# A sine-attention block on one core: SyncE's load credit first, two sines of one unit side by side, and VectorE's norms, transposes and biases between the sigmoids

### What does this kernel compute?

```python
# x: (16, 512, 128); 16 heads of 8; FREQS = [31, 37, 41, 43, 47]; temp, alpha (16, 5), phi (16, 5)
def attn(x):
    q, k, v = heads(x @ Wq.T + bq), heads(x @ Wk.T + bk), heads(x @ Wv.T + bv)
    sim = einsum('bhid,bhjd->bhij', q, k) / sqrt(8) / (abs(temperature) + 0.1)
    scores = sum(alpha[:, f] * sin(2 * pi * sim / freq[f] + phi[:, f]) for f in range(5))
    w = sigmoid(scores)
    w = w / (sum(w, -1) + 1e-10)
    out = merge(einsum('bhij,bhjd->bhid', w, v)) @ Wo.T + bo
    return layernorm(out) * gamma + beta
def ffn(x):
    return tanh(x @ weight @ aux_weight1 @ aux_weight2 + bias)
x = x + 0.5 * ffn(layernorm(x))
x = x + attn(layernorm(x))
x = x + 0.5 * ffn(layernorm(x))
```

### Which lines change?

- SyncE gives the credit on `b_ld` as its first act; before, it did so behind the loads of the second pair. The second part of the first row's query image is written after the load issued at `next_pair(i, 1)`.
- The order of the sines in a half starts each pair with two sines of one unit, then two of the other, then alternates; the first addition of a unit reads the sine just before (`m - 1`, was `m - 2`).
- x's statistics, norm and transposes for the next row but one move from the start of a row's first half to the end of the row before; the transposes of x1, the keys' and queries' biases and the split are placed between the halves' sines, with TensorE's transposes there ahead of the last attention products of the half, into bank A. Several copies on VectorE take another `m`.
- In the setup, some PSUM copies, constants and the first keys' and queries' biases go from VectorE to ScalarE; gamma, beta and the value bias get a semaphore of their own (`s_gb`); GpSimd writes the first row's key image only after the second pair's loads have landed.
- The loops over rows end one row earlier, with that row written out, because the last row to be prepared has no successor.

The diff, cut to its core:

```diff
@@ order of the sines
-            return [(2 * pair + a, f) for pair in range(UNITS // 2) for f in range(NF) for a in range(2)]
+            head = [(0, 0), (0, 1), (1, 0), (1, 1)] + [(a, f) for f in range(2, NF) for a in range(2)]
+            return [(2 * pair + a, f) for pair in range(UNITS // 2) for a, f in head]
...
-            return added(m + 2 if order()[m][1] == 0 else m)
+            return added(m + 1 if order()[m][1] == 0 else m)
@@ SyncE
+            for slot in range(2):
+                sp.sem_inc(b_ld[slot], PAIR_DMAS * 16)
             sp.dma_start(px[0], x[0].rearrange("(p t) d -> p t d", t=TC)).then_inc(f_x[0], 16)
...
             first_pair_queries(1)
-            for slot in range(2):
-                sp.sem_inc(b_ld[slot], PAIR_DMAS * 16)
-            for part in range(HALVES):
-                write_queries(0, part)
+            write_queries(0, 0)
...
                 next_pair(i, 1)
+                if first:
+                    write_queries(0, 1)
@@ TensorE
-            X_T_FROM, X_FF_FROM, V1_FROM, OUT_FROM = (set_of(m * BLOCKS) for m in (6, 15, 18, 33))
-            X1_T_FROM, X2_T_FROM, V0_FROM = (set_of(m * BLOCKS) for m in (4, 12, 16))
-            X2_FF_FROM, KEYS_FROM, QUERIES_FROM = (set_of(m * BLOCKS) for m in (20, 27, 35))
+            X_FF_FROM, V1_FROM, OUT_FROM = (set_of(m * BLOCKS) for m in (15, 18, 33))
+            X2_T_FROM, V0_FROM = (set_of(m * BLOCKS) for m in (9, 16))
+            X2_FF_FROM, KEYS_FROM = (set_of(m * BLOCKS) for m in (20, 30))
...
+                    if half == 1 and further:
+                        pe.wait_ge(b_xk, b + FIRST + 1)
+                        for part in range(2):
+                            project(BK_A, 0, part, hTa, b_qps)
                     pe.wait_ge(b_v, b * HALVES + half + 1)
...
                     for t in range(TC):
                         pe.wait_ge(b_sig, b * UNITS_ROW + half * UNITS + G + t)
                         attend(half, 0, t)
+                    if half == 0 and further:
+                        pe.wait_ge(a_n2, b + 1)
+                        pe.wait_ge(b_v, b * HALVES + 2)
+                        if not first:
+                            pe.wait_ge(c_z, b)
+                        x1_transposed()
+                    if half == 1 and more:
+                        pe.wait_ge(a_n1, b + 2)
+                        pe.wait_ge(b_xq, b + FIRST + 1)
+                        for t in range(TC):
+                            x_transposed(BK_A, t)
                     pe.wait_ge(b_sig, b * UNITS_ROW + (half + 1) * UNITS)
                     for t in range(TC if end else TC - 1):
                         attend(half, 1, t)
@@ GpSimd
+            pool.wait_ge(b_first, FIRST_DMAS * 16)
             for part in range(HALVES):
                 first_image_keys(part)
...
                     write_image(b + 1, 1)
+                if more:
+                    rstd_x(b + 1)
@@ ScalarE, setup
+            act.wait_ge(s_qkps, 1)
+            act.activation(wqk[:, :, :], ps[:, 1, 0:2 * P].rearrange("p (a n) -> p a n", a=2), ACT.Copy)
+            act.activation(wqk_x[:, :, :], ps[:, 1, 2 * P:].rearrange("p (a n) -> p a n", a=2), ACT.Copy).then_inc(s_setup, 1)
+            act.wait_ge(s_cst, 16)
+            for c in range(2):
+                act.activation(k_const[:, c, :], cst[:, C_KC0 + c:C_KC0 + c + 1].to_broadcast([P, L]), ACT.Copy).then_inc(s_staged, 1)
             first_tanh(1, 0)
+            act.wait_ge(s_wps, 5)
+            act.activation(gb_bc[:, :, :], ps[:, 5, P:3 * P].rearrange("p (a n) -> p a n", a=2), ACT.Copy)
+            for half in range(HALVES):
+                ins = act.activation(by_bank_row(bv_bc, half), by_head(ps[:, 5, 3 * P:4 * P], half), ACT.Copy)
+            ins.then_inc(s_gb, 1)
...
+            act.wait_ge(b_kps, 1)
+            act.activation(xk[:, :], ps[:, BK_B, :], ACT.Identity, bias=bqk[:, 1:2]).then_inc(b_xk, 1)
+            act.wait_ge(b_qps, 1)
+            act.activation(xq[:, :], ps[:, BK_A, :], ACT.Identity, bias=bqk[:, 0:1]).then_inc(b_xq, 1)
@@ VectorE
-                        before = sins[:, (m - 2) % SINS, :]
+                        before = sins[:, (m - 1) % SINS, :]
...
-                    if m == (7 if first else 0) and further:
+                    if first and m == 7:
                         x_spread(b)
-                    if m == (10 if first else 1) and further:
+                    if first and m == 10:
                         normalise_x(b)
-                    if m == 1 and not first:
+                    if m == 3 and not first:
                         copy_pv(b - 1, 1)
...
-                    if m == (19 if first else 7) and further:
-                        copy_x_transposed(b)
+                    if first and m == 19:
+                        copy_x_transposed(b, BK_B)
...
                 def second_half(m):
 
-                    if m == 1:
-                        if not first:
-                            normalise_x2(b)
+                    if m == 0 and not first:
+                        normalise_x2(b)
+                    if m == 3:
                         copy_pv(b, 0)
-                    if m == 5 and further:
-                        copy_x1_transposed(b)
-                    if m == 14 and not first:
+                    if m == 13 and not first:
                         copy_x2_transposed(b)
                     if m == 20 and not last:
                         copy_values(b + 1, 0, BK_A)
-                    if m == 27 and further:
-                        take_keys(b + FIRST, BK_A)
 
                 add_sines(b, 0, first_half)
                 layer_norms(b, b, further, not first)
+                if further:
+                    copy_x1_transposed(b)
                 if first:
-                    split(1)
+                    split_keys(1)
+                    split_queries(1)
                 add_sines(b, 1, second_half)
                 if further:
-                    take_queries(b + FIRST)
+                    take_keys(b + FIRST, BK_A)
+                if more:
+                    x_spread(b + 1)
                 if not first:
                     make_out(b)
                 if further:
-                    split(b + FIRST)
+                    split_keys(b + FIRST)
+                if more:
+                    normalise_x(b + 1)
+                if further:
+                    take_queries(b + FIRST)
+                    split_queries(b + FIRST)
+                if more:
+                    copy_x_transposed(b + 1)
```

More of the change, by code:

```diff
@@ L215, in build @@
         s_brow = sem("bias_rows_split")
+        s_gb = sem("gamma_beta_and_value_bias_spread")
         x_kps = sem("first_pair_keys_in_psum")
@@ L348, in build @@
         FIRST_DMAS, FIRST_KEY_DMAS = 20, 12
-        KEY_STEPS = 6
+        KEY_STEPS = 4
         QUERY_IMAGE, KEY_IMAGE = 3, 6
@@ L643, in spread_tables @@
                 pe.wait_ge(s_const, N_CONST * 16)
-                nc.tensor.matmul(ps[:, 5, 0:H * NF + 1], one, misc, start=True, stop=True)
+                nc.tensor.matmul(ps[:, 6, P:P + H * NF + 1], one, misc, start=True, stop=True)
                 nc.tensor.matmul(ps[:, 5, P:P + 2 * P], one, rows[0:1, 1:3, :], start=True, stop=True)
@@ L758, in attend_last, with x_transposed, x1_transposed @@
                 attend(half, 1, TC - 1, slice(part * L // 2, (part + 1) * L // 2), part == 1)
-            X_T_FROM, X_FF_FROM, V1_FROM, OUT_FROM = (set_of(m * BLOCKS) for m in (6, 15, 18, 33))
-            X1_T_FROM, X2_T_FROM, V0_FROM = (set_of(m * BLOCKS) for m in (4, 12, 16))
-            X2_FF_FROM, KEYS_FROM, QUERIES_FROM = (set_of(m * BLOCKS) for m in (20, 27, 35))
+            X_FF_FROM, V1_FROM, OUT_FROM = (set_of(m * BLOCKS) for m in (15, 18, 33))
+            X2_T_FROM, V0_FROM = (set_of(m * BLOCKS) for m in (9, 16))
+            X2_FF_FROM, KEYS_FROM = (set_of(m * BLOCKS) for m in (20, 30))
             V0_1, H_T_1, KEYS_1, QUERIES_1, V1_1, X_T_1, X_FF_1 = (set_of(m * BLOCKS) for m in (2, 9, 14, 18, 23, 17, 28))
+            def x_transposed(bank, t):
+                mm = transpose(bank, wa, t)
+                if t == TC - 1:
+                    mm.then_inc(a_t1, 1)
+            def x1_transposed():
+                for t in range(TC):
+                    mm = transpose(BK_A, wa, t)
+                mm.then_inc(a_t2, 1)
             def heads_product(s):
@@ L788, in beside_first_half @@
             def beside_first_half(b, s, first, further):
-                x_t, x_ff, v1 = (X_T_1, X_FF_1, V1_1) if first else (X_T_FROM, X_FF_FROM, V1_FROM)
+                x_ff, v1 = (X_FF_1, V1_1) if first else (X_FF_FROM, V1_FROM)
                 if first:
@@ L813, in beside_first_half @@
                 if further:
-                    if x_t <= s < x_t + TC:
-                        if s == x_t:
+                    if first and X_T_1 <= s < X_T_1 + TC:
+                        if s == X_T_1:
+                            pe.wait_ge(f_c[1], 2)
```

(117 more changed lines are left out.)

### Where does the old version spend its time?

How to read it: one execution, slowest core, us unless ns; L and a number is a source line. 1 busy time by engine, 2 the same in 40 slices (tenths; PEclk the granted TensorE clock), 3 DMA queues, 4 the chain that set the end, 5 groups by cost and what they waited for, 6 DMA issues and landing times.

```text
span 3040.1 us, 31325 instructions
## 1 busy us (share of the span) xinstructions
PE 2140.6 (70%) x8457; PEld 1083.9 (36%) x8457; DVE 2740.4 (90%) x2402; ACT 2905.9 (96%) x2092; POOL 254.4 (8%) x371
## 2 busy tenths in 40 slices
PE   3676777777676777776777677777676777766763
PEld 2333333433333433333433333433333433333331
DVE  5999999999999999899999989989999998889884
ACT  2899999999999999999999999999999999999994
POOL 3010101000010010101000010010100100010000
PEclk7999998998999999899999989989999998999996
DMA  4464455544555544555544555544556544555320
GB/s 115 113 131 96 108 111 130 118 96 101 113 111 123 124 91 106 111 104 134 108 99 109 113 111 126 114 88 102 123 108 135 105 91 100 116 119 125 76 64 20
DMA packets 101112, 325.88 MB, mean 107 GB/s; under 512 B 38219, under 2 KB 39378, under 8 KB 78546
## 3 DMA queue, kind: packets, MB, share of 16 engines
q1 hardware_dynamic: 71938, 240.80, 32.8%
q0 software_dynamic: 28704, 84.44, 16.2%
q10 hardware_dynamic: 432, 0.20, 0.0%
HBM read 216.22 MB, written 103.55 MB: 105 GB/s over the span
## 4 chain that ended last, share of the span: by engine, by line
ACT 55%; issue 23%; DVE 15%; PE 5%; SPq 1%; ACTq 1%; DMA 1%; DVEq 0%; POOL 0%; POOLq 0%
ACT sins L1075 39%; DVE acc L1457 14%; ACT acc L1084 12%; PE ps L742 2%; PE ps L750 2%; ACT L1084 1%; ACT L1075 1%; SPq L466 1%; ACTq L1073 1%; ACT hc L1090 0%; ACT wa L1097 0%; DMA kt<-k_image 0%; DVE v_s L1314 0%; ACTq L1072 0%; PE ps L664 0%
## 5 line engine op out<-in xcount | busy, mean ns | idle before, releaser
L1075 ACT ACTIVATE sins<-ps 128x1536 f32<-128x1536 f32 (+1 forms) x1728 | 2313.2, 1495 | 38.9 <-DVE acc L1457 28.6
L742 PE MATMUL ps<-qt,kt 128*128 128x512 f32 x5120 | 1676.7, 437 | 566.8 <-ACT sins L1075 513.9
L1457 DVE SCALAR_TENSOR_TENSOR acc<-acc,ratio,sins 128x2048 f32<-128x2048 f32 x768 | 1753.3, 2346 | 0.0
L742 PEld LDWEIGHTS ps<-qt,kt 128*128 128x128 f32 x5120 | 846.9, 192 | 1295.8 <-ACT sins L1075 1153.1
L1457 DVE SCALAR_TENSOR_TENSOR acc<-sins,ratio 128x2048 f32<-128x2048 f32 x256 | 591.5, 2341 | 51.0 <-ACT sins L1075 51.0
L750 PE MATMUL ps<-acc,v_s 128*32 128x512 f32 x2296 | 330.9, 681 | 290.6 <-ACT acc L1084 290.2
L1084 ACT ACTIVATE acc<-acc,alpha_s 128x2048 f32<-128x2048 f32 x256 | 490.9, 1991 | 0.4
L750 PEld LDWEIGHTS ps<-acc,v_s 128*32 128x32 f32 x2296 | 55.8, 118 | 547.5 <-ACT acc L1084 431.8
L984 POOL DMA_DIRECT2D q_image<-q_hi x60 | 34.7, 579 | 1383.8 <-DMA kt<-k_image 1331.9
L987 POOL DMA_DIRECT2D k_image<-k_sp x180 | 100.3, 565 | 3.9 <-issue 3.9
L1007 POOL TENSOR_TENSOR rs<-var,mhalf 128x8 f32<-128x8 f32 x17 | 28.2, 1659 | 734.5 <-DVE var L1145 734.5
(11 more groups left out here) (145 smaller groups left out, 740.3 us busy)
## 6 DMA issues: line engine op xcount, KB each, us to landing
qt<-q_image SPq DMA_DIRECT2D x504, 320.0 KB, 5.9
q_image<-q_hi POOLq DMA_DIRECT2D x60, 640.0 KB, 12.2
kt<-k_image SPq DMA_DIRECT2D x252, 128.0 KB, 6.8
k_image<-k_sp POOLq DMA_DIRECT2D x192, 128.0 KB, 15.6
q_image<-q_lo POOLq DMA_DIRECT2D x30, 640.0 KB, 13.1
oT_scratch<-o_sb SPq DMA_DIRECT2D x256, 16.0 KB
hc<-oT_scratch SPq DMA_DIRECT2D x16, 256.0 KB, 2.7
xc<-x_scratch SPq DMA_DIRECT2D x16, 256.0 KB, 2.8
```

Source lines behind the costliest of these rows:

```text
L742: mm = nc.tensor.matmul(ps[:, (s % SETS) * BANKS_SET + i, :], kt[:, slot, a, P * kb:P * (kb + 1)], qt[:, slot, f, :], start=True, stop=True)
L1075: act.activation(ring[:, at:at + hi - lo, :], ps[:, bank:bank + hi - lo, :], ACT.Sin, scale=-TWO_PI_DOWN).then_inc(b_sin, 1)
L1457: ins = nc.vector.scalar_tensor_tensor(out=acc[:, unit, :], in0=before, scalar=ratio[:, h, f - 1:f], in1=sins[:, m % SINS, :], op0=ALU.mul ...
```

### What were the times without the change?

| | |
|---|---|
| median of 3 runs | 3045.74 us (3044.34 to 3045.94) |
| profiled execution, its own time | 3041.86 us |
| its span | 3040.1 us |
| mean granted TensorE clock | 0.923 of full |
| busy, ACT / DVE / PE / POOL | 2905.9 (96%) / 2740.4 (90%) / 2140.6 (70%) / 254.4 us (8%) |
| sines on ACT (L1075), 1728 of 1495 ns | 2313.2 us |
| additions on DVE (L1457), 768 of 2346 ns and 256 of 2341 ns | 1753.3 + 591.5 us |
| sigmoids on ACT (L1084), 256 of 1991 ns | 490.9 us |
| largest shares of the chain that ended last | ACT 55%, issue 23%, DVE 15%, PE 5% |

### What happened to the run time?

New time over old: 0.9832, so faster.

| | before | after |
|---|---|---|
| median | 3045.04 us (3042.01 to 3045.94, 4 runs) | 2992.89 us (2992.75 to 2994.8, 4 runs) |
| ratio to before | | 0.9832, 95% interval 0.9815 to 0.9849 |
| span of the profiled execution | 3040.1 us | 2991.1 us |
| start to row 1's first sine | 254.70 us | 240.01 us |
| row 1's first sine to the last half's first sine | 2656.18 us | 2621.98 us |

The change makes the kernel 52 us faster, 9 us better than the 3002 us forecast and inside the range. The first row is row 0, and row 1 is the one behind it. Of the 49.0 us between the two spans, 14.7 came from the first row, 34.2 from the rows behind it, 0.1 from the tail. These parts come from one traced execution of each kernel (3041.86 and 2992.89 us); the traced one of the kernel before was the fastest of its four.

The account below looks back on a forecast made before the run. The prediction took ScalarE to bound the kernel, busy 2905.9 us of 3040.1 us, leaving only its idle time to gain. It summed 3045.7 - 24 (start) - 20 (steady rows) to about 3002 us, range 2989 to 3017.

Parts of the forecast that it names:

- the start: Start of the kernel: credit first lets sines begin near 27 us, additions near 41 us, 29 us earlier; net 24 us.
- the steady rows: Later rows: nearly all 25 us of ScalarE's waits for VectorE go, less TensorE's transposes in 30 halves; net 20 us.
- What bounds the kernel: Whole kernel: ScalarE, busy 2905.9 us of a 3040.1 us span; a change can give only its idle time.
- the term that gives back for the loads: First row: 5 us given back because pair 1 and above all pair 2 will partly arrive late.
- the price of a wait: Later rows: 25 us of ScalarE's waits for VectorE, of which nearly all should go.
- the price of the moved work: Ahead of each half: transposes before the last attention products can cost TensorE 0.1 to 0.2 us in each of 30 halves.
- Why the order helps: Each half: two sines of one unit side by side let the first addition start one sine, about 1.9 us, earlier.
- The strongest way to the other side: Turns from sigmoids to sines: transposes and copies hold ScalarE 2 us at 30 turns, about 3062 us; slower given 0.04.

### Why was the prediction right in its sum and wrong in the size of both its terms?

The prediction was 3045.7 us, less 24 us at the start, less 20 us in the steady rows, 3002 us. Measured: 2992.89 us from 3045.04 us. The traces put the two terms at 14.7 us and 34.2 us: one 9 us too large, the other 14 us too small. That the time came inside the range is in part luck, as the two cancel to 5 us; the rest of the miss of 9 us is the difference between the traced executions, 49 us apart, and the medians, 52 us apart. The start's term is known to about 3 us only: in three traces of kernels with the same setup the first sine came at 28.38, 31.23 and 31.42 us.

**The main cause of the gain** is that ScalarE, the bounding engine, is no longer interrupted inside the sines of the later rows. The later rows, from row 1's first sine to the last half's, took 2656.18 us before and 2621.98 us after. ScalarE's idle time there (the stretch less its busy time) fell from 2656.18 - 2625.61 = 30.6 us to 2621.98 - 2617.28 = 4.7 us, and its waits from 300 to 2850 us were, before (two lines) and after (one line; in all, times, longest):

```profile
ACT sins L1075 <- DVE acc L1457: 24.1, 78, 0.4
ACT sins L1075 <- PE ps L742: 3.8, 11, 0.4
...
ACT sins L1116 <- PE ps L745: 2.5, 8, 0.4
```

The order of the sines alone made the kernel 20.7 us faster (3023.83 us); with the old order put back in the changed kernel, 17.2 us were lost again (3010.05 us). Both parts, the order and the work moved into the sigmoids, take 19 to 20 us each off the later rows, and 34.2 together. The second cause is the credit: 13.6 us alone (3030.91 us), 12.2 us when taken out of the changed kernel (3005.12 us).

**What bounds the kernel: right.** ScalarE was 96% busy and is 97% busy now; everything gained was idle time or waits of that engine, or their direct cost.

**The start, sized 24 us, measured 14.7: the term that gives back for the loads was too small.** The sines were to begin near 27 us and the additions near 41 us; they began at 28.38 and 41.84 us, the latter 28.1 us earlier than before. The prediction gave back 5 us for late loads of pairs 1 and 2; 13.4 us went, 9.2 in the first half, whose last sine ends 18.85 us earlier, and 4.2 in the second. ScalarE's waits where this shows, in the changed kernel:

```profile
57.86 2.95 ACT L1116 ACTIVATE sins<-ps 128x1536 f32<-128x1536 f32 x2 [5.68 <-PE ps L745]
...
79.94 1.45 ACT L1116 ACTIVATE sins<-ps 128x1536 f32<-128x1536 f32 x1 [3.30 <-PE ps L745]
...
86.98 2.79 ACT L1116 ACTIVATE sins<-ps 128x1536 f32<-128x1536 f32 x2 [5.60 <-PE ps L745]
...
108.95 18.08 ACT L1116 ACTIVATE sins<-ps 128x1536 f32<-128x1536 f32 x14 [2.16 <-PE ps L745]
...
184.68 2.79 ACT L1116 ACTIVATE sins<-ps 128x1536 f32<-128x1536 f32 x2 [4.12 <-PE ps L745]
```

The 5.68 us are the load of pair 1, the 5.60 us that of pair 2, the 2.16 us that of pair 3. The 3.30 us are no load: TensorE stands there behind its product for row 1's queries, which waits for VectorE's key biases, and the kernel before has this wait too (3.89 us), as it has one of 2.12 us at pair 3. So what came new in the first half are pairs 1 and 2. VectorE's side shows the price: from its first addition to the half's last sine it idles 13.2 of 85.2 us, before 4.2 of 76.0, and the 9.1 us more are nearly all of the 9.2. One piece of it, 5.23 us, is no wait for sines: VectorE stands still for a small power on GpSimd, issued only behind the key image, and the key image waits for pair 1's loads:

```profile
67.11 1.12 DVE L1180 TENSOR_SCALAR wa<-xa,mv_x,rs_x 128x128 f32<-128x128 f32 x4 [5.23 <-POOL rs_x L1012]
```

The other 4.12 us, in the second half, are the load of pair 6, which the prediction did not look for. The loads as a whole bound the first row: letting the key image go at once changed which pair was late and left the time where it was (2992.76 us). How pair 6's load became late is read from the traces: VectorE copies the first half's attention output 8.5 us after the half's first sine instead of 4.7, SyncE's stores of it start after that copy, and the load stands behind them. The four kernels with the later copy all have this wait (3.00 to 4.12 us), the three with the earlier one have none; the copy's place alone was not tried.

**The steady rows, sized 20 us, measured 34.2: the price of a wait was too small and the price of the moved work too large.** The prediction took the 25 us of waits for VectorE as what there was to gain, and took off 5 us for TensorE's transposes at the turns from sigmoids to sines. Three corrections. First, the listed waits for VectorE did go, 24.1 us to none, and ScalarE's idle time fell by 25.9 us. Second, ScalarE's busy time for the same instructions fell too, from 2625.61 to 2617.28 us, 8.3 us that no view of waits shows; see the last section. Third, the transposes ahead of the last attention products cost nothing that can be seen: ScalarE's waits for TensorE in the later rows went from 3.8 us in 11 to 2.5 us in 8, and the sines start 1.3 us (the table load) behind the last sigmoid, as before. VectorE is done in time: it idles 2.89 us before a half's first addition, with all the moved work behind it.

**Why the order helps: half right.** The prediction gave as the reason that two sines of one unit side by side let the first addition start one sine (1.9 us) earlier in each half. It starts 1.3 us earlier (4.27 us instead of 5.61 us after the half's first sine), but the third addition comes 10.53 us after the first sine in both kernels, as the second one still has to wait for its sine. What the order changes for good, in every pair, is the ring: the second slot of a pair's start is free after the pair's first addition instead of its second, a sine sooner against its need. That is worked out from the program and not tried by itself; it agrees with the kernel that has the new order and nothing else, where the waits at sets 22 and 49 of a first half, which wait for such second slots, are gone and one at set 46 stays. The new order alone leaves 14.5 us of waits; with VectorE's side work moved out of the sines as well, none is left.

**The strongest way to the other side**, that the transposes at each turn hold ScalarE 2 us and the time is 3062 us, did not come about: no turn in the later rows holds it.

### What carries over to other kernels?

When the bounding engine is 96% busy, its many short waits are worth more than their listed sum: count them, and add about 0.1 us each for the overlap that is lost. Free a ring's slots in the order in which the producer needs them, and move the consumer's side work to where the producer does something else; either alone leaves some waits. A start that is brought forward meets the loads that used to hide behind it: before giving a number, go through each load of the first row against its new time of need, the later pairs too.

### What did the runs show of the hardware that was not expected?

An interrupted row of activations costs ScalarE busy time, not only idle time. From ScalarE's timeline of the changed kernel, one set alone against a run of several, both 128x1536:

```profile
50.72 1.45 ACT L1116 ACTIVATE sins<-ps 128x1536 f32<-128x1536 f32 x1 [0.46 <-PE ps L745]
...
90.23 2.79 ACT L1116 ACTIVATE sins<-ps 128x1536 f32<-128x1536 f32 x2 [0.46 <-PE ps L745]
93.18 13.61 ACT L1116 ACTIVATE sins<-ps 128x1536 f32<-128x1536 f32 x10 [0.16 <-PE ps L745]
```

One takes 1.45 us, two take 2.79, ten take 13.61: each that follows without a gap adds 1.34 to 1.35 us, so a gap costs 0.10 to 0.11 us beside itself. The later rows have 89 - 8 = 81 listed waits fewer, and 8.3 us less busy time: 0.10 us each. With the order alone it was 50 fewer and 4.9 us (0.10 us each). With the old order put back it was 55 fewer and only 2.7 us (0.05 us each): there some delays are too short to be listed. The last five sets of a first half take 5.97 us in one row and 6.22 us in another, with no wait listed inside either. How much such delays add up to was not measured. The Trainium skill, page "ScalarE: Activation LUTs", section "What ACT_TABLE_LOAD costs", says that activations issued back to back overlap by about 93 ns; this case's trace comes close to it, with 100 to 110 ns.

DMA issues on SyncE's queue also slow down beside GpSimd's DMAs: the twelve issues of pair 1's queries took 22.0 us before (38.14 to 60.14 us), with GpSimd issuing the key image at 40.82 us, and 15.9 us in the changed kernel (36.13 to 52.07 us), where the key image waits. With the key image at once again they took 22.6 us (38.99 to 61.62 us). The other traces fall in line: 23.8 us with the credit alone and 22.0 us with the order alone, where the key image goes at once, and 16.0 us with the old order put back and 15.9 us with the late credit, where it waits. Whether GpSimd's issues or the transfers themselves hold SyncE was not separated.
